# Experts stage of a fused embedding kernel: output products ahead of the inner transposes, gated products ahead of the result sum, page table in four parts

## The chip, the cores and the metric

The kernel runs on one NeuronCore of a Trainium2 chip. The metric is the device time of one execution in microseconds (us); the lower the better. The engines have short names in the profile: PE is TensorE's matrix multiplier and PEld its weight loads, DVE is VectorE, ACT is ScalarE, POOL is GpSimd, SP is the engine that issues the plain DMAs. A semaphore is the only thing that orders one engine against another; within one engine the instructions run in the order in which the program lists them.

## The reference, cut to what matters

The reference tokenises 64 samples (an attention over 4x4 windows of an image, and a text field), mixes the tokens with a linear attention, and ends with a mixture of experts. Only the last part is touched by the change:

```python
logits = jnp.einsum('bsd,de->bse', x, gate_w) + gate_b          # 16 experts
probs = jax.nn.softmax(logits, axis=-1)
top_probs, top_idx = jax.lax.top_k(probs, 2)
top_probs = top_probs / jnp.sum(top_probs, axis=-1, keepdims=True)
dispatch = jnp.sum(jax.nn.one_hot(top_idx, n_experts) * top_probs[..., None], axis=-2)
h1 = jnp.einsum('bsd,edh->bseh', x, w1)                          # 64 -> 128
h2 = jnp.einsum('bsd,edh->bseh', x, w2)
hidden = jax.nn.silu(h1) * h2
expert_out = jnp.einsum('bseh,eho->bseo', hidden, w3)            # 128 -> 64
out = h + jnp.einsum('bseo,bse->bso', expert_out, dispatch)
```

Each of 64 x 384 = 24,576 tokens has two experts out of 16.

## The kernel before, in words

The kernel runs five stages one after the other: constants, text, windows, mixing and experts. The mixing stage sorts every token into a page: 128 token rows that share the same pair of experts. There are 320 pages in HBM. A page row holds the residual sum (64 numbers), the normalised token in fp16, its number in the output, a code that says which two experts, and two gates.

The function `experts` works through the pages in 160 groups of two pages (J = 2). Each engine has its own program; in all of them `body(g, ...)` is the share of one step, and the same `run` calls it for g from -1 to 161. The flags say what a step does: `nxt` prepares group g+1, `cur` works on group g, `prev` on group g-1, `old` on group g-2. So four groups are in flight at a time. The first steps are written out, the middle ones are a loop of eight steps (u = 0 to 7), the last ones are written out again.

What one group passes through, with the names that the profile shows:

- SP loads the two pages into `x_rows` (eight slots, used in turn).
- PE transposes the tokens into `p_x` (line 1637), DVE copies them to `xt` (1696).
- PE multiplies by w1 and w2 of the two experts of both pages into `p_h` (1630, eight matmuls).
- ACT makes silu of one half, `act` (1674). DVE multiplies it by the other half and by the gate into `hid` (1709, four instructions): these are the gated products.
- PE transposes the gated products into `p_ht` (1643, four): the inner transposes. ACT copies them to `hid_t` (1670).
- PE multiplies by w3 into `p_y` (1654, eight records): the output products. There is one buffer `p_y`.
- DVE adds the residual into `y` (1702): the result sum. POOL scatters the rows of `y` to the output (1724, two indirect DMAs).

The order of the work is written by hand as the order of these pieces in each engine's `body`. Two waits matter here. In PE's body the output products of group g-2 wait for `y_done` at g-2, which is the result sum of group g-3, because it must have read `p_y` before `p_y` is written again. The inner transposes of group g-1 wait for `hid_done` at g, which is the gated products of group g-1.

Which experts a page has is a table, `chosen`, that DVE makes from the codes of the pages (`table`, lines 1682 to 1687): one reduction, then two small instructions. PE reads the table into registers (`experts_of`, line 1611). The first 16 entries come from one small DMA. The other 304 come from a second one, issued after the first eight loads of pages; their table is made in DVE's body at g = -1. PE runs 50 matmuls without a use (`warm_up`, 1607) ahead of the first real work of the stage.

Of the kernel before, what the change touches and what calls it, by code (L numbers as in the profile page):

```python
# [22 lines left out]
FP32 = mybir.dt.float32  # L23
FP16 = mybir.dt.float16
# [4 lines left out]
ALU = mybir.AluOpType  # L29
# [3 lines left out]
C = 64  # L33
P = 128
# [21 lines left out]
PAGES = DUOS + (B * TOK - DUOS) // (P - STEP_T)  # L56
PAGES += -PAGES % 2
ROW = 132
ROW_X, ROW_NO, ROW_CODE, ROW_GATE = C, 2 * C, 2 * C + 1, 2 * C + 2
# [10 lines left out]
def wait(engine, sem, value):  # L70

    if isinstance(value, int) and value <= 0:
        return
    engine.wait_ge(sem, value)  # L74
# [21 lines left out]
def columns(parts):  # L96
    at, out = 0, {}
    for name, n in parts:
        out[name] = (at, at + n)
        at += n  # L100
    return out, at
# [65 lines left out]
W_AT, W_N = columns(W_PARTS)  # L167
# [1368 lines left out]
def experts(nc, n):  # L1536

    with ExitStack() as ctx:
        def sb(name, shape, dt=FP32):
            return ctx.enter_context(nc.sbuf_tensor(name, shape, dt))  # L1540
# [4 lines left out]
        J = PER_GROUP  # L1545
        GROUPS_E = PAGES // J
        SLOTS = 8
        FIRST = J * SLOTS
        SEEN = STEP_T + 2
        rows = sb("x_rows", [P, SLOTS, J, ROW], U32)  # L1550
        xt = sb("xt", [P, 2, J, P], FP16)
        page_codes = sb("page_codes", [1, PAGES, SEEN], U32)
        code_top = sb("code_top", [1, PAGES], I32)
# [3 lines left out]
        hid_t = sb("hid_t", [P, 2, 2 * J, P])  # L1557
        y = sb("y", [P, SLOTS, J, C])
        p_h = [bank(f"p_h{k}", 2) for k in range(2)]
        p_ht = [bank(f"p_ht{k}") for k in range(2)]  # L1560
        p_x, p_y = bank("p_x"), bank("p_y")
        p_xt = p_x[:, 0:J * P // 2].bitcast(FP16)
# [3 lines left out]
        s = {name: n.sem("x_" + name) for name in names.split()}  # L1566
        rows_in = [n.sem(f"x_rows_in{k}") for k in range(SLOTS)]
        y_sent = [n.sem(f"x_y_sent{k}") for k in range(SLOTS)]
        out_rows = n.out.rearrange("b t c -> (b t) c")
        page_rows = n.pages.rearrange("(g j p) w -> g p j w", j=J, p=P)  # L1570
        page_heads = n.pages.rearrange("(o g p) w -> o g p w", o=1, p=P)[:, :, 0:SEEN, ROW_CODE]
        ident16 = n.h[:, F16_AT["ident16"][0]:F16_AT["ident16"][1]]
        ident = n.f[:, F32_AT["ident"][0]:F32_AT["ident"][1]]

        with nc.Block() as block:
# [25 lines left out]
            @block.tensor  # L1601
            def _(pe):
                mm = nc.tensor.matmul

                def warm_up(times):
                    for _ in range(times):
                        mm(p_y[:, 0:256], ident16, n.h[:, 0:256], start=True, stop=True)

                def experts_of(u, i):
                    at = bass.ds(FIRST * i + J * u, J) if not isinstance(i, int) else slice(FIRST * i + J * u, FIRST * i + J * u + J)  # L1610
                    return nc.values_load_multi_w_load_instructions(chosen[0:1, at, :].rearrange("o j e -> o (j e)"), engines=[mybir.EngineType.PE],
                                                                    min_val=0, max_val=E_N - 1, skip_runtime_bounds_check_because="chosen by a table of expert numbers")[1]

                loaded = {}
                warm_up(40)

                def body(g, u, i, nxt, cur, prev, old):
                    v = u % 2
                    un, i_n = (u + 1) % SLOTS, i + 1 if u == SLOTS - 1 else i
                    if nxt and not cur:  # L1620
                        warm_up(10)
                        pe.wait_ge(s["top_first"], 1)
                    if cur and u == 0:
                        loaded[0] = experts_of(0, i)
                    if cur:
                        pe.wait_ge(s["x_copied"], g + 1)
                        wait(pe, s["hid_done"], g - 1)
                        for je, e in enumerate(loaded[u]):
                            for part in range(2):
                                last = mm(p_h[v][:, 2 * P * je:2 * P * je + 2 * P], xt[:, v, je // 2, :],  # L1630
                                          n.w12[:, bass.ds(e, 1), part, :, :].rearrange("p o w h -> p (o w h)"), start=(part == 0), stop=(part == 1))
                        last.then_inc(s["h_ready"], 1)
                    if nxt:
                        pe.wait_ge(rows_in[un], 16 * (i_n + 1))
                        wait(pe, s["x_copied"], g + 1)
                        for j in range(J):
                            last = nc.tensor.transpose(p_xt[:, P * j:P * j + P], rows[:, un, j, ROW_X:ROW_X + C].bitcast(FP16), ident16)  # L1637
                        last.then_inc(s["x_turned"], 1)
                    if prev:
                        pe.wait_ge(s["hid_done"], g)  # L1640
                        wait(pe, s["t_copied"], g - 2)
                        for je in range(2 * J):
                            last = nc.tensor.transpose(p_ht[1 - v][:, P * je:P * je + P], hid[:, 1 - v, je, :], ident)  # L1643
                        last.then_inc(s["t_ready"], 1)
                    if nxt and cur and u < SLOTS - 1:
                        loaded[u + 1] = experts_of(u + 1, i)
                    if isinstance(g, int) and g == SLOTS - 1:
                        pe.wait_ge(s["top_rest"], 1)
                    if old:
                        before = loaded[u - 2] if u >= 2 else experts_of((u - 2) % SLOTS, i - 1)  # L1650
                        pe.wait_ge(s["t_copied"], g - 1)
                        wait(pe, s["y_done"], g - 2)
                        for je, e in enumerate(before):
                            last = mm(p_y[:, P * (je // 2):P * (je // 2) + P], hid_t[:, v, je, :],  # L1654
                                      n.w[:, bass.ds(e * C + W_AT["w3"][0], C)].unsqueeze(1).broadcast_to([P, 2, C]),
                                      start=(je % 2 == 0), stop=(je % 2 == 1))
                        last.then_inc(s["y_ready"], 1)

                run(pe, body)

            @block.scalar
# [16 lines left out]
            @block.vector  # L1678
            def _(dve):
                V = nc.vector  # L1680

                def table(part, loaded_sem, top_sem):
                    dve.wait_ge(loaded_sem, 16)
                    V.tensor_reduce(code_top[:, part], page_codes[:, part, :], X, ALU.max).then_inc(top_sem[0], 1)  # L1684
                    dve.wait_ge(top_sem[0], 1)
                    V.tensor_scalar(chosen[:, part, 0], code_top[:, part], E_N - 1, None, ALU.bitwise_and)
                    V.tensor_scalar(chosen[:, part, 1], code_top[:, part], 4, None, ALU.logical_shift_right).then_inc(top_sem[1], 1)

                table(slice(0, FIRST), s["codes_first"], (s["max_first"], s["top_first"]))

                def body(g, u, i, nxt, cur, prev, old):
                    v = u % 2
                    if nxt:
                        dve.wait_ge(s["x_turned"], g + 2)  # L1694
                        wait(dve, s["h_ready"], g)
                        V.tensor_copy(xt[:, 1 - v, :, :].rearrange("p j t -> p (j t)"), p_xt).then_inc(s["x_copied"], 1)  # L1696
                    if nxt and not cur:
                        table(slice(FIRST, PAGES), s["codes_rest"], (s["max_rest"], s["top_rest"]))
                    if old:
                        uo = (u - 2) % SLOTS  # L1700
                        dve.wait_ge(s["y_ready"], g - 1)
                        V.tensor_tensor(y[:, uo, :, :], p_y[:, 0:J * P].rearrange("p (j k c) -> p j k c", j=J, k=2)[:, :, 0, :],  # L1702
                                        rows[:, uo, :, 0:C].bitcast(FP32), ALU.add).then_inc(s["y_done"], 1)
                    if cur:
                        dve.wait_ge(s["silu_done"], g + 1)
                        wait(dve, s["t_ready"], g - 1)
                        for je in range(2 * J):
                            at = ROW_GATE + je % 2
                            last = V.scalar_tensor_tensor(hid[:, v, je, :], by_expert(p_h[v])[:, je, 1, :], rows[:, u, je // 2, at:at + 1].bitcast(FP32),  # L1709
                                                          act1[:, v, je, :], ALU.mult, ALU.mult)  # L1710
                        last.then_inc(s["hid_done"], 1)

                run(dve, body)

# [70 lines left out]
```

## Time and profile before

| what | value |
|---|---|
| three timed runs | 2235.66, 2243.88, 2244.47 us, median 2243.88 |
| the profiled execution | 2236.95 us |
| its span, first to last instruction | 2235.2 us (so 1.75 us lie around it) |
| mean granted TensorE clock | 0.95 |
| busy share of the span | PE 84%, PEld 51%, DVE 74%, ACT 57%, POOL 53% |
| the experts stage | from about 1661 us to the end at 2235 us |
| instructions of the experts stage | gated products 640, output products 1280, result sums 160, scatters 320 |

The stage of experts is a quarter of the time. The busy shares of the whole span mix five stages with different limits; the numbers that say something about the change are those of this stage, shown further below. A number such as `x4` in a row is a count of instructions that were merged into it, and what stands in brackets at its end is how long the engine sat idle ahead of it and what released it.

### The profile page before, as it was taken

What the parts mean: (1) busy time and instruction counts of PE and PEld (TensorE: products, weight loads), DVE (VectorE), ACT (ScalarE), POOL (GpSimd) and SP (SyncE); (2) the same over time, 40 slices, a digit from 0 to 9 for tenths busy, and PEclk for the clock granted to TensorE, in tenths of its full rate; (3) what the DMA queues carried; (4) which work ended last, traced back from release to release, by engine and by line L of the source; (5) the groups of instructions that cost most, each with busy time, mean ns of one, the idle gap of its engine ahead of it and who ended that gap; (6) DMA issues with size and microseconds to landing.
All of it is one profiled execution on the core that took longest, in us unless ns stands there. A gap on an engine that the chain in (4) does not pass through costs nothing. (4 is left out here: it accounts for less than half of the span.)

```text
span 2235.2 us, 42987 instructions
## 1 busy us (share of the span) xinstructions
PE 1885.0 (84%) x11012; PEld 1147.9 (51%) x11013; DVE 1644.2 (74%) x4901; ACT 1267.0 (57%) x2317; POOL 1192.3 (53%) x1420
## 2 busy tenths in 40 slices
PE   4888689999999999999678888888627888888886
PEld 2555533333333333333256676666526666666665
DVE  5999869999999999999637777777614444444443
ACT  3888757676777777767456666666402333333332
POOL 0000066767676767676204666666644555555555
PEclk9888789999999999999889999999759999999999
DMA  8655312222222222222000000000121222222211
GB/s 188 136 131 127 117 38 77 93 75 94 75 94 75 94 75 94 75 94 75 0 1 15 28 28 29 28 28 27 33 45 42 52 50 51 55 56 55 54 46 23
DMA packets 122220, 143.80 MB, mean 64 GB/s; under 512 B 16974, under 2 KB 103873, under 8 KB 113808
## 3 DMA queue, kind: packets, MB, share of 16 engines
q1 hardware_dynamic: 105744, 123.37, 20.2%
q0 software_dynamic: 16384, 19.37, 2.7%
q8 instruction: 37, 0.61, 0.1%
q14 instruction: 55, 0.45, 0.1%
HBM read 101.73 MB, written 45.09 MB: 66 GB/s over the span
## 5 line engine op out<-in xcount | busy, mean ns | idle before, releaser
L1724 POOL DMA_INDIRECT out_h<-y,x_rows x320 | 314.4, 983 | 262.2 <-DVE y L1702 199.5
L1670 ACT ACTIVATE hid_t<-p_ht 128x512 f32<-128x512 f32 x160 | 95.5, 597 | 380.2 <-PE p_ht L1643 380.2
L982 POOL TENSOR_TENSOR tree<-xs 128x1024 f32<-128x1024 f32 x64 | 164.7, 2573 | 253.1 <-POOLq L79 253.1
L815 PE MATMUL p_kv<-xs,wv 128*128 128x512 f32 x512 | 262.6, 595 | 0.0
L1702 DVE TENSOR_TENSOR y<-p_y,x_rows 128x128 f32<-128x128 f32 x160 | 46.7, 292 | 291.7 <-PE p_y L1654 291.7
L779 PE MATMUL p_kv<-xs,wk 128*128 128x512 f32 x512 | 233.0, 598 | 0.0
L1479 POOL DMA_INDIRECT pages<-rows,place_i x192 | 194.7, 1014 | 67.8 <-issue 67.2
L1654 PE MATMUL p_y<-w,hid_t 128*128 x1280 | 182.7, 284 | 30.9 <-issue 23.2
L854 ACT ACTIVATE w_wide<-p_w 128x512 f32<-128x512 f32 x256 | 152.2, 595 | 70.8 <-PE p_w L801 62.1
L1654 PEld LDWEIGHTS p_y<-w,hid_t 128*128 128x128 f32 x1280 | 155.0, 190 | 62.9 <-issue 62.8
L1630 PE MATMUL p_h<-w,xt 128*128 x1280 | 170.4, 275 | 15.8 <-DVE xt L1696 10.3
L1709 DVE SCALAR_TENSOR_TENSOR hid<-p_h,x_rows,act 128x128 f32<-128x128 f32 x640 | 178.9, 342 | 1.7 <-ACT act L1674 1.7
L922 DVE TENSOR_TENSOR qk<-p_kv,qs 128x512 f32<-128x512 f32 x256 | 165.3, 683 | 10.0 <-PE p_kv L779 2.4
L951 DVE TENSOR_TENSOR wv_prod<-p_kv,w_wide 128x512 f32<-128x512 f32 x256 | 169.4, 685 | 1.0 <-PE p_kv L815 1.0
L912 DVE TENSOR_REDUCE agg<-wv_prod 128x32 f32<-128x512 f32 x256 | 166.1, 670 | 2.3
L998 POOL TENSOR_TENSOR ex_rstd<-ex,rstd 128x512 f32<-128x512 f32 x64 | 81.3, 1270 | 154.8 <-ACT ex L868 154.8
L1643 PE MATMUL p_ht<-f,hid 128*128 128x128 f32 x640 | 105.4, 288 | 61.8 <-DVE hid L1709 61.7
L1630 PEld LDWEIGHTS p_h<-w,xt 128*128 128x128 f16 x1280 | 124.8, 97 | 37.3 <-issue 19.5
L779 PEld LDWEIGHTS p_kv<-xs,wk 128*128 128x128 f32 x512 | 93.1, 192 | 93.8 <-issue 63.5
L849 ACT ACTIVATE squares<-xs 128x2048 f32<-128x2048 f32 x64 | 127.1, 1987 | 0.0
L801 PE MATMUL p_w<-w_parts,h 128*128 128x512 f16 x256 | 98.8, 386 | 19.4 <-ACT w_wide L854 15.9
L1643 PEld LDWEIGHTS p_ht<-f,hid 128*128 128x128 f32 x640 | 67.5, 141 | 86.9 <-DVE hid L1709 86.4
(285 smaller groups left out, 4533.6 us busy)
## 6 DMA issues: line engine op xcount, KB each, us to landing
xs<-in_x SPq DMA_DIRECT2D x64, 1024.0 KB, 5.0
pages<-pad SPq DMA_DIRECT2D x16, 1320.0 KB, 9.3
x_rows<-pages SPq DMA_DIRECT2D x160, 132.0 KB, 2.2
out_h<-y,x_rows POOLq DMA_INDIRECT x320, 2.2
ids<-in_ids SPq DMA_DIRECT2D x16, 256.0 KB, 5.2
pos<-in_pos SPq DMA_DIRECT2D x16, 256.0 KB, 3.4
pages<-rows,place_i POOLq DMA_INDIRECT x192, 2.3
raw<-in_w SPq DMA_DIRECT2D x4, 512.0 KB, 11.9
```

The costliest lines, as they stand in the source:

```text
L779: mm(p_kv[c % 3][:, :], n.wk[:, :], window_order(xs[:, u, px[c]]), start=True, stop=True).then_inc(s["k_ready"], 1)
L815: mm(p_kv[(c + 1) % 3][:, :], n.wv[:, :], window_order(xs[:, uv, px[c]]), start=True, stop=True).then_inc(s["v_ready"], 1)
L912: V.tensor_reduce(chunk_windows(agg[:, :], c), wv[:, c % 2, :].rearrange("p (col row k) -> p col row k", col=16, row=2), X, ALU.add).then_ ...
L922: V.tensor_tensor(qk[:, c, :].rearrange("p (col row k) -> p col row k", col=16, row=2), p_kv[c % 3][:, :].rearrange("p (col row k) -> p co ...
L951: V.tensor_tensor(wv[:, c % 2, :], p_kv[(c + 1) % 3][:, :], w_wide[:, c % 2, :], ALU.mult).then_inc(s["wv_done"], 1)
L982: G.tensor_tensor(tree1[:, :].rearrange("p (y rowx) -> p y rowx", y=8), xs[:, un, :].rearrange("p (y h rowx) -> p y h rowx", h=2, rowx=128 ...
L1479: G.indirect_dma_start(out=n.pages, out_offset=bass.IndirectOffsetOnAxis(ap=place_i[:, (u - 8) % 4, r:r + 1], axis=0), in_=rows[:, (u - 8) ...
L1630: last = mm(p_h[v][:, 2 * P * je:2 * P * je + 2 * P], xt[:, v, je // 2, :], n.w12[:, bass.ds(e, 1), part, :, :].rearrange("p o w h -> p (o ...
L1643: last = nc.tensor.transpose(p_ht[1 - v][:, P * je:P * je + P], hid[:, 1 - v, je, :], ident)
L1654: last = mm(p_y[:, P * (je // 2):P * (je // 2) + P], hid_t[:, v, je, :], n.w[:, bass.ds(e * C + W_AT["w3"][0], C)].unsqueeze(1).broadcast_ ...
L1709: last = V.scalar_tensor_tensor(hid[:, v, je, :], by_expert(p_h[v])[:, je, 1, :], rows[:, u, je // 2, at:at + 1].bitcast(FP32), act1[:, v, ...
L1724: nc.gpsimd.indirect_dma_start(out=out_rows, out_offset=bass.IndirectOffsetOnAxis(ap=rows[:, uo, j, ROW_NO:ROW_NO + 1], axis=0), in_=y[:, ...
```

## The change

PE's body: the output products (group g-2) now stand before the inner transposes (group g-1); before, they stood after them and after the reading of the expert numbers. DVE's body: the gated products (group g) now stand before the result sum (group g-2); before, after it. The waits themselves are the same ones. The table of the other 304 entries is made in four parts of 76, in DVE's bodies of g = 3 to 6, at their ends; PE waits for all four at the end of its body of g = 7. Of the 50 warm-up matmuls 24 stay: 16 ahead of the first token transposes and 8 behind them.

```diff
@@ PE @@
-                warm_up(40)
+                warm_up(16)
...
                     if nxt and not cur:
-                        warm_up(10)
+                        pe.wait_ge(rows_in[un], 16 * (i_n + 1))
+                        for j in range(J):
+                            last = nc.tensor.transpose(p_xt[:, P * j:P * j + P], rows[:, un, j, ROW_X:ROW_X + C].bitcast(FP16), ident16)
+                        last.then_inc(s["x_turned"], 1)
+                        warm_up(8)
                         pe.wait_ge(s["top_first"], 1)
...
-                    if nxt:
+                    if nxt and cur:
                         pe.wait_ge(rows_in[un], 16 * (i_n + 1))
-                        wait(pe, s["x_copied"], g + 1)
+                        pe.wait_ge(s["x_copied"], g + 1)
...
+                    if old:
+                        chosen_e = loaded[u - 2] if u >= 2 else experts_of((u - 2) % SLOTS, i - 1)
+                        pe.wait_ge(s["t_copied"], g - 1)
+                        wait(pe, s["y_done"], g - 2)
+                        for je, e in enumerate(chosen_e):
+                            last = mm(p_y[...], hid_t[:, v, je, :], ...)
+                        last.then_inc(s["y_ready"], 1)
                     if prev:
                         pe.wait_ge(s["hid_done"], g)
                         wait(pe, s["t_copied"], g - 2)
...
                     if isinstance(g, int) and g == SLOTS - 1:
-                        pe.wait_ge(s["top_rest"], 1)
-                    if old:
-                        before = loaded[u - 2] if u >= 2 else experts_of((u - 2) % SLOTS, i - 1)
-                        pe.wait_ge(s["t_copied"], g - 1)
-                        wait(pe, s["y_done"], g - 2)
-                        ...
+                        pe.wait_ge(s["top_rest"], REST_PARTS)
@@ DVE @@
                         V.tensor_copy(xt[:, 1 - v, :, :].rearrange("p j t -> p (j t)"), p_xt).then_inc(s["x_copied"], 1)
-                    if nxt and not cur:
-                        table(slice(FIRST, PAGES), s["codes_rest"], (s["max_rest"], s["top_rest"]))
-                    if old:
-                        uo = (u - 2) % SLOTS
-                        dve.wait_ge(s["y_ready"], g - 1)
-                        V.tensor_tensor(y[:, uo, :, :], ...).then_inc(s["y_done"], 1)
                     if cur:
                         dve.wait_ge(s["silu_done"], g + 1)
...
                         last.then_inc(s["hid_done"], 1)
+                    if old:
+                        uo = (u - 2) % SLOTS
+                        dve.wait_ge(s["y_ready"], g - 1)
+                        V.tensor_tensor(y[:, uo, :, :], ...).then_inc(s["y_done"], 1)
+                    if isinstance(g, int) and REST_AT <= g < REST_AT + REST_PARTS:
+                        k = g - REST_AT
+                        table(slice(FIRST + REST * k, FIRST + REST * (k + 1)), s["codes_rest"], (s["max_rest"], s["top_rest"]), k)
```

DVE in the loop of eight steps, its first step and the start of the second, before the change (`xt` is the copy for g+1, `y` the sum of g-2, `hid` the products of g):

```order
L1696 COPY xt<-p_x 128x256
L1701 REGISTER_ALU
L1702 TENSOR_TENSOR y<-p_y,x_rows 128x128
L1705 REGISTER_ALU
L1709 SCALAR_TENSOR_TENSOR hid<-p_h,x_rows,act 128x128 x4
L1694 REGISTER_ALU
L1696 COPY xt<-p_x 128x256
```

The same place of DVE after the change:

```order
L1702 COPY xt<-p_x 128x256
L1704 REGISTER_ALU
L74 REGISTER_ALU
L1708 SCALAR_TENSOR_TENSOR hid<-p_h,x_rows,act 128x128 x4
L1714 TENSOR_TENSOR y<-p_y,x_rows 128x128
L1700 REGISTER_ALU
L1702 COPY xt<-p_x 128x256
```

The four `hid` instructions have moved ahead of the one `y` instruction of the same step; nothing is added or removed.

PE in the loop, the third step (u = 2), from the token transposes `p_x` of g+1 on, before the change (`p_ht` is group g-1, `p_y` group g-2; an ISA row sets an address from a register):

```order
L1637 MATMUL p_x<-h,x_rows 128x128 x2
L1643 MATMUL p_ht<-f,hid 128x128 x4
L1611 ISA
L1611 TENSOR_LOAD chosen
L1654 ISA
L1654 MATMUL p_y<-w,hid_t 128x128
```

The same place of PE after the change:

```order
L1643 MATMUL p_x<-h,x_rows 128x128 x2
L1650 ISA
L1650 MATMUL p_y<-w,hid_t 128x128
...
L1658 MATMUL p_ht<-f,hid 128x128 x4
L1613 ISA
L1613 TENSOR_LOAD chosen
L1632 REGISTER_ALU
L1636 ISA
L1636 MATMUL p_h<-w,xt 128x256
```

All the `p_y` instructions of the step have moved ahead of the `p_ht` transposes, and the reading of the expert numbers now stands between `p_ht` and the `p_h` of the next step.

PE at the start of the stage, before the change:

```order
L1607 MATMUL p_y<-h 128x256 x50
L1637 MATMUL p_x<-h,x_rows 128x128 x2
L1611 TENSOR_LOAD chosen
L1630 ISA
L1630 MATMUL p_h<-w,xt 128x256
```

And after it:

```order
L1609 MATMUL p_y<-h 128x256 x16
L1625 MATMUL p_x<-h,x_rows 128x128 x2
L1609 MATMUL p_y<-h 128x256 x8
L1613 TENSOR_LOAD chosen
L1636 ISA
L1636 MATMUL p_h<-w,xt 128x256
```

The first token transposes have moved ahead of the last eight warm-up matmuls, and 26 of these matmuls are gone.

## Rows read from the trace of the kernel before

**Rows 1.** Waits, 1730 to 2170 us: who waited for whom, us in total, times, longest.

```profile
DVE y L1702 <- PE p_y L1654: 236.3, 129, 2.3
```

**Rows 2.** Windows, one loop stretch: length, busy PE, PEld, DVE, ACT, POOL, PEclk, DMA.

```profile
1730.00:1785.00 55.00, 44.90 (x355) 36.45 (x355) 24.61 (x96) 17.52 (x33) 31.52 (x33) 1.00 0.21 53
```

**Rows 3.** Timeline of one step: start, us, engine, line, operation [idle before <-releaser].

```profile
1911.43 1.16 PE L1654 MATMUL p_y<-w,hid_t 128*128 x8
1912.43 1.03 PE L1630 MATMUL p_h<-w,xt 128*128 x8
1912.63 0.29 DVE L1702 TENSOR_TENSOR y<-p_y,x_rows 128x128 f32<-128x128 f32 x1 [1.78 <-PE p_y L1654]
1912.83 1.12 DVE L1709 SCALAR_TENSOR_TENSOR hid<-p_h,x_rows,act 128x128 f32<-128x128 f32 x4
1913.87 0.28 DVE L1696 COPY xt<-p_x 128x256 f16<-128x256 f16 x1
1914.01 0.66 PE L1643 MATMUL p_ht<-f,hid 128*128 128x128 f32 x4 [0.43 <-DVE hid L1709]
1914.70 0.60 ACT L1670 ACTIVATE hid_t<-p_ht 128x512 f32<-128x512 f32 x1 [2.22 <-PE p_ht L1643]
1914.74 1.16 PE L1654 MATMUL p_y<-w,hid_t 128*128 x8
```

**Rows 4.** Timeline, the first step of the loop.

```profile
1923.75 0.65 PE L1643 MATMUL p_ht<-f,hid 128*128 128x128 f32 x4
1924.52 0.60 ACT L1670 ACTIVATE hid_t<-p_ht 128x512 f32<-128x512 f32 x1 [2.12 <-PE p_ht L1643]
```

**Rows 5.** Timeline, the start of the stage.

```profile
1668.95 0.29 DVE L1696 COPY xt<-p_x 128x256 f16<-128x256 f16 x1 [5.15 <-PE p_x L1637]
1669.38 1.22 PE L1630 MATMUL p_h<-w,xt 128*128 x8 [0.47 <-DVE xt L1696]
1670.64 0.60 ACT L1674 ACTIVATE act<-p_h 128x512 f32<-128x512 f32 x1 [8.36 <-PE p_h L1630]
1676.98 2.67 DVE L1684 TENSOR_REDUCE code_top<-page_codes 1x304 int32<-1x2432 uint32 x1 [7.74 <-DMA page_codes<-pages]
1680.35 1.10 DVE L1709 SCALAR_TENSOR_TENSOR hid<-p_h,x_rows,act 128x128 f32<-128x128 f32 x4
1682.45 1.06 PE L1643 MATMUL p_ht<-f,hid 128*128 128x128 f32 x4
1683.31 1.92 PE L1630 MATMUL p_h<-w,xt 128*128 x8
1683.55 0.60 ACT L1670 ACTIVATE hid_t<-p_ht 128x512 f32<-128x512 f32 x1 [12.32 <-PE p_ht L1643]
1684.05 0.59 ACT L1674 ACTIVATE act<-p_h 128x512 f32<-128x512 f32 x1
1684.67 1.13 DVE L1709 SCALAR_TENSOR_TENSOR hid<-p_h,x_rows,act 128x128 f32<-128x128 f32 x4 [1.68 <-ACT act L1674]
1687.76 1.12 DVE L1709 SCALAR_TENSOR_TENSOR hid<-p_h,x_rows,act 128x128 f32<-128x128 f32 x4
```

**Rows 6.** Timeline, the end of the stage.

```profile
2222.15 1.12 DVE L1709 SCALAR_TENSOR_TENSOR hid<-p_h,x_rows,act 128x128 f32<-128x128 f32 x4
2225.71 1.15 PE L1654 MATMUL p_y<-w,hid_t 128*128 x8 [0.59 <-DVE y L1702]
2230.82 0.98 POOL L1724 DMA_INDIRECT out_h<-y,x_rows  x1 [0.30 <-issue]
```

**Rows 7.** Windows in the text stage; columns as in rows 2.

```profile
180.00:190.00 10.00, 8.82 (x77) 6.20 (x74) 9.83 (x30) 7.89 (x9) 0.00 (x0) 0.97 0.41 72
200.00:210.00 10.00, 7.65 (x33) 5.48 (x32) 9.90 (x25) 7.88 (x12) 0.00 (x0) 0.66 0.59 147
```

**Rows 8.** Timeline of PE in those windows, after two idle stretches.

```profile
187.94 1.50 PE L475 MATMUL p_ctx<-w,hidden 128*128 128x2 f32 x12 [1.18 <-ACT hidden L528]
202.36 0.80 PE L475 MATMUL p_ctx<-w,hidden 128*128 128x2 f32 x3 [2.35 <-ACT hidden L528]
```

More of the change, by code:

```diff
@@ L1549, in experts @@
         SEEN = STEP_T + 2
+        REST_AT, REST_PARTS = 3, 4
+        REST = (PAGES - FIRST) // REST_PARTS
         rows = sb("x_rows", [P, SLOTS, J, ROW], U32)
@@ L1638, in body @@
                         last.then_inc(s["x_turned"], 1)
+                    if old:
[3 more added lines that the diff above has]
+                        for je, e in enumerate(chosen_e):
+                            last = mm(p_y[:, P * (je // 2):P * (je // 2) + P], hid_t[:, v, je, :],
+                                      n.w[:, bass.ds(e * C + W_AT["w3"][0], C)].unsqueeze(1).broadcast_to([P, 2, C]),
+                                      start=(je % 2 == 0), stop=(je % 2 == 1))
+                        last.then_inc(s["y_ready"], 1)
                     if prev:
@@ L1647, in body @@
                     if isinstance(g, int) and g == SLOTS - 1:
-                        pe.wait_ge(s["top_rest"], 1)
-                    if old:
-                        before = loaded[u - 2] if u >= 2 else experts_of((u - 2) % SLOTS, i - 1)
-                        pe.wait_ge(s["t_copied"], g - 1)
-                        wait(pe, s["y_done"], g - 2)
[L1653 to L1657, printed above, removed]
+                        pe.wait_ge(s["top_rest"], REST_PARTS)
                 run(pe, body)
@@ L1680, in _, with table @@
                 V = nc.vector
-                def table(part, loaded_sem, top_sem):
+                def table(part, loaded_sem, top_sem, before=0):
                     dve.wait_ge(loaded_sem, 16)
                     V.tensor_reduce(code_top[:, part], page_codes[:, part, :], X, ALU.max).then_inc(top_sem[0], 1)
-                    dve.wait_ge(top_sem[0], 1)
+                    dve.wait_ge(top_sem[0], before + 1)
                     V.tensor_scalar(chosen[:, part, 0], code_top[:, part], E_N - 1, None, ALU.bitwise_and)
@@ L1696, in body @@
                         V.tensor_copy(xt[:, 1 - v, :, :].rearrange("p j t -> p (j t)"), p_xt).then_inc(s["x_copied"], 1)
-                    if nxt and not cur:
-                        table(slice(FIRST, PAGES), s["codes_rest"], (s["max_rest"], s["top_rest"]))
-                    if old:
-                        uo = (u - 2) % SLOTS
-                        dve.wait_ge(s["y_ready"], g - 1)
-                        V.tensor_tensor(y[:, uo, :, :], p_y[:, 0:J * P].rearrange("p (j k c) -> p j k c", j=J, k=2)[:, :, 0, :],
-                                        rows[:, uo, :, 0:C].bitcast(FP32), ALU.add).then_inc(s["y_done"], 1)
                     if cur:
@@ L1711, in body @@
                         last.then_inc(s["hid_done"], 1)
+                    if old:
+                        uo = (u - 2) % SLOTS
+                        dve.wait_ge(s["y_ready"], g - 1)
+                        V.tensor_tensor(y[:, uo, :, :], p_y[:, 0:J * P].rearrange("p (j k c) -> p j k c", j=J, k=2)[:, :, 0, :],
+                                        rows[:, uo, :, 0:C].bitcast(FP32), ALU.add).then_inc(s["y_done"], 1)
+                    if isinstance(g, int) and REST_AT <= g < REST_AT + REST_PARTS:
+                        k = g - REST_AT
+                        table(slice(FIRST + REST * k, FIRST + REST * (k + 1)), s["codes_rest"], (s["max_rest"], s["top_rest"]), k)
                 run(dve, body)
```

## The prediction, made before the changed kernel was run

> **What bounds the kernel now.** I read the windows first. In a stretch of the loop the clock is at its upper level (1.00), PE is busy 44.90 of 55 us and DVE 24.61 [rows 2]: no engine is full, so something goes round in a circle. The list of waits says what: DVE waited 236.3 us in 129 steps for the output products ahead of the result sum [rows 1]. The timeline of one step closes the circle [rows 3]. Output products start at 1911.43, the result sum at 1912.63 (1.20 later), the gated products at 1912.83 (0.20 later), the inner transposes at 1914.01 (1.18 later, PE having sat idle 0.43), and the next output products at 1914.74 (0.73 later). 1.20 + 0.20 + 1.18 + 0.73 = 3.31 us a step: every hop of it is a wait or a queue, and nothing else sets the time. Over the stage: the gated products of group 2 start at 1687.76 [rows 5], those of group 159 at 2222.15 [rows 6], so 534.39 us for 157 steps, 3.404 us each; the 0.09 over 3.31 are the expert numbers that PE reads twice in some steps.
>
> **The moved instructions.** The change cuts this circle where it is drawn (DVE's gated products no longer stand behind the result sum, nor the inner transposes before the output products), so the question is what circle is closed instead. Follow the waits, which are the same. The output products of group g-2 wait for the result sum of g-3. That sum now stands in DVE's step g-1 behind the gated products of g-1. The inner transposes of g-1 stand on PE behind those output products. So in one step: gated products of g-1, sum of g-3, output products of g-2, inner transposes of g-1, ACT's copy of them, ACT's silu of g, gated products of g. Before, the sum of g-3 came ahead of the gated products of g-1, and the transposes did not stand behind the output products. The two moves, each harmless by itself, put the output products in a row with the gated products and ACT, which had been beside them. Priced from the rows:
>
> Gated products to the next instruction of DVE: 1912.83 to 1913.87, 1.04 [rows 3]. The sum: 0.29 [rows 3]. Its semaphore to PE's next matmul: the copy at 1668.95 ends at 1669.24 and PE starts at 1669.38, 0.14 [rows 5]; as low as 0.06 where the gated products end at 1913.95 and the transposes start at 1914.01 [rows 3], as high as 0.26 at the end, where a sum ran up to 2225.45 and PE started at 2225.71 (that one may have waited for its expert numbers too) [rows 6]. I take 0.14. Output products to the next matmul: 1911.43 to 1912.43, 1.00 [rows 3]. Transposes to ACT's copy: 0.69 from a standing start [rows 3], 0.77 when they come straight behind other matmuls, 1923.75 to 1924.52 [rows 4]. With the 1.00 I take 0.69, as the pipe's own delay is then counted once; as the load of a weight is pulled ahead, 0.1 less is possible, and 0.08 more by rows 4. Copy to silu: 1683.55 to 1684.05, 0.50; silu to gated products: 1684.05 to 1684.67, 0.62 [rows 5].
>
> 1.04 + 0.29 + 0.14 + 1.00 + 0.69 + 0.50 + 0.62 = 4.28 us a step, between 4.10 and 4.48. Against 3.404 that is 0.876 more; times 157 steps 137.5 us more, between 109 and 169.
>
> What lies beside it: PE is busy 44.90 of 55 us [rows 2], 2.78 us of each 3.404, so about 1.5 us of each 4.28 will be idle on PE, ahead of the output products, and the double readings of expert numbers (0.09 a step on the mean) vanish in it. POOL's 31.52 of 55 us [rows 2] are 1.95 us a step, covered. The transposes no longer make PE wait for the gated products (0.43 [rows 3]): that stall goes, but only because PE gets to them later.
>
> **The page table and the warm-up.** Before, the token products of group 0 start at 1669.38, and then everything stands until the reduction of 304 entries, which starts at 1676.98 when its DMA has landed, runs 2.67, and the two small instructions are done; the gated products of group 0 start at 1680.35 [rows 5]. With the table at step 3 group 0 goes on: silu 1.26 behind the token products (1669.38 to 1670.64 [rows 5]) and the gated products 0.62 behind that, 1671.26. That is 9.1 us gained at the least, if the stage's first products start no earlier. 26 warm-up matmuls less are worth up to 3.3 us more (eight matmuls of their width take 1.03 us [rows 3]), unless the first pages have not landed by then. I take 10.5. From group 0 to group 2 it was 7.41 us with the lower clock; a circle without the output products (1.18 + 0.69 + 0.50 + 0.62 = 2.99) gives 5.98 for two at the upper clock. I take half of the 1.4 and less, 0.5. Together 11, between 8 and 13.5. The four parts of the table cost a quarter of 2.67 each and two short instructions, about 1.1 us on DVE behind the sum, where DVE has 4.28 - 1.33 = 2.9 us to the next gated products and only a copy of 0.28 to do: nothing. The wait of PE at step 7 finds the last part made.
>
> **The end.** Before, from the gated products of 159 to the last scatter's start 2230.82 - 2222.15 = 8.67, with scatters queued on POOL [rows 6]. After, POOL has no queue: result sum of 159 about 5.1 after its gated products, first scatter some 1.1 later, the second 1.3 after: 7.5. One us less.
>
> **The sum.** 2236.95 + 137.5 - 11 - 1 = 2362.4, against the profiled execution's own 2236.95; the median of the three runs shown, 2243.88, is 0.3% above it, and I leave that difference in the range. Forecast 2362 us, 5.6% slower.
>
> **The clock, and a rule that speaks against.** After a 1.18 us pause of PE the clock was 0.97 over ten microseconds, after one of 2.35 us it was 0.66 [rows 7, 8]. The pause that I expect, 1.5 us in each step, lies between, nearer to the first, and the work around it is denser than in the text stage; so I take the upper level of 2.4 GHz. At the lower one (1.2 GHz) the same eight matmuls take 1.92 rather than 1.03 us, and transposes to copy 1682.45 to 1683.55, 1.10 rather than 0.69 [rows 3, 5]: 0.89 + 0.41 = 1.3 us a step more. The Trainium skill, page "TensorE: Matmul & The Clock Gate", section "A second HAM failure mode: psum-queue depth-cycling", says that short pauses of PE between groups of matmuls, if frequent, can make the clock swing between its levels and cost throughput. In this trace no row of this stage shows such swings (0.43 us pauses, clock 1.00 [rows 2, 3]); by that rule the step would be between 4.28 and 5.58 us.
>
> **The rivals.**
> - The clock falls. Place: PE's pause ahead of the output products. It decides if the pauses of 1.5 us count as the 2.35 us one did. Price 1.3 us a step at most, 157 steps, 204 us: 2566; half of the time 2464. Against it, the windows after 1.18 us. Chance 0.07.
> - Faster: the sum and the output products stay off the path, and the circle is gated products, transposes, copy, silu: 2.99 us a step. Place: PE's wait for the result sum. It needs the sum of g-3 to be over before the gated products of g-1 begin, or PE to pass the output products by. 2236.95 - 157 x 0.414 - 12 = 2160. For it: it is what the waits of DVE [rows 1] make one look for. Against it: DVE and PE each keep their order, and the sum stands behind. Chance 0.04.
> - The change does only half: the step stays near 3.4 us because the new circle overlaps more than the starts in the rows let me see, and only the start gains: 2236.95 - 12 = 2225. Chance 0.02, half of it faster by over 0.5% and half within.
> - A milder form of the forecast, a step of 3.7 to 4.0 us where hops overlap (2271 to 2318): 0.05.
> - The forecast, 4.10 to 4.48 us a step: 0.82.
>
> **How the numbers follow.** The forecast's own range is 2331 to 2397. The clock is reached only in part, the milder case too: 2320 to 2405. 0.5%, or 11 us, is what a measurement of this kernel can tell from no change. Slower 0.82 + 0.07 + 0.05 = 0.94, faster 0.04 + 0.01 = 0.05, within 0.5% 0.01.
>
> **What would show it.** Right: in the loop, result sums that start right behind the gated products and no longer wait for PE; output products that PE begins about 1.47 us after the gated products, having waited for the result sum; a step of 4.28 us with no difference between the eight; gated products that wait for silu; gated products of group 0 near 1670 and no gap until group 1; PEclk 1.00. Wrong: a step under 4 us, a clock under 1.00 in the loop, or DVE waiting for output products as before.

## The result and the profile after

The changed kernel takes 2379.05 us, median of four runs (2374.06 to 2379.95), against 2240.63 us before (2235.66 to 2244.47). The ratio is 1.0615, with a 95% interval from 1.0585 to 1.0644: 6% slower, as forecast in sign and nearly in size (2362 us). The profiled execution took 2378.84 us, its span is 2377.0 us.

The waits of the loop, 1730 to 2310 us of the changed kernel (engine and line, what it waited for, us in total, times, longest):

```profile
ACT hid_t L1676 <- PE p_ht L1658: 439.1, 133, 4.6
DVE hid L1708 <- ACT act L1680: 381.2, 133, 4.1
...
PE p_y L1650 <- DVE y L1714: 202.5, 132, 1.8
```

The wait of [rows 1], DVE's for the output products, is gone from the list. In its place stands the opposite one: PE waits 202.5 us for the result sum, and DVE 381.2 us for silu. One step of the changed kernel (start, us, engine, line, operation):

```profile
1995.37 1.13 DVE L1708 SCALAR_TENSOR_TENSOR hid<-p_h,x_rows,act 128x128 f32<-128x128 f32 x4 [2.81 <-ACT act L1680]
1996.41 0.28 DVE L1714 TENSOR_TENSOR y<-p_y,x_rows 128x128 f32<-128x128 f32 x1
1996.95 1.15 PE L1650 MATMUL p_y<-w,hid_t 128*128 x8 [1.65 <-DVE y L1714]
1997.94 0.60 PE L1658 MATMUL p_ht<-f,hid 128*128 128x128 f32 x4
1998.58 0.60 ACT L1676 ACTIVATE hid_t<-p_ht 128x512 f32<-128x512 f32 x1 [3.24 <-PE p_ht L1658]
1999.07 0.59 ACT L1680 ACTIVATE act<-p_h 128x512 f32<-128x512 f32 x1
1999.70 0.61 DVE L1708 SCALAR_TENSOR_TENSOR hid<-p_h,x_rows,act 128x128 f32<-128x128 f32 x2 [2.81 <-ACT act L1680]
```

This is the circle of the prediction, hop by hop (compare [rows 3]): 1.04 from the gated products to the sum, 0.28 for the sum, 0.26 to the output products, 0.99 to the transposes, 0.64 to ACT's copy, 0.49 to silu, 0.63 to the next gated products. The sum is 4.33 us. PE stands still 1.65 us ahead of the output products.

The start of the stage, where [rows 5] had a hole of ten microseconds:

```profile
1666.53 1.04 PE L1636 MATMUL p_h<-w,xt 128*128 x8
...
1668.23 1.12 DVE L1708 SCALAR_TENSOR_TENSOR hid<-p_h,x_rows,act 128x128 f32<-128x128 f32 x4 [0.23 <-ACT act L1680]
...
1674.21 1.12 DVE L1708 SCALAR_TENSOR_TENSOR hid<-p_h,x_rows,act 128x128 f32<-128x128 f32 x4 [1.67 <-ACT act L1680]
...
1679.78 0.76 DVE L1690 TENSOR_REDUCE code_top<-page_codes 1x76 int32<-1x608 uint32 x1
```

The gated products of group 0 start at 1668.23 instead of 1680.35, those of group 2 at 1674.21 instead of 1687.76. A part of the table is a reduction of 0.76 us behind the sum, and the step in which it stands is 4.33 us like the others.

The windows of the loop and PE around a slow step (windows: length, busy PE, PEld, DVE, ACT, POOL, PEclk, DMA share, GB/s):

```profile
1745.00:1800.00 55.00, 34.48 (x281) 28.52 (x278) 19.77 (x78) 13.02 (x24) 24.38 (x25) 1.00 0.16 41
...
1940.00:2000.00 60.00, 39.95 (x302) 32.64 (x300) 20.07 (x80) 15.20 (x28) 27.13 (x28) 0.94 0.16 43
...
1984.02 1.91 PE L1636 MATMUL p_h<-w,xt 128*128 x8
1986.96 2.07 PE L1650 MATMUL p_y<-w,hid_t 128*128 x8 [0.82 <-DVE y L1714]
```

PE was busy 44.90 of 55 us before [rows 2] and is now busy 34.48. Most steps run at the upper level of the clock; a few run at the lower one, and there the same eight matmuls take 1.91 rather than 1.14 us. Three steps of the 157 after group 2 took 5.66 us, one 5.53, one at the very end 5.51, three more between 4.54 and 4.91; over 4.33 these eight make 7.5 us together. Steps at the turn of the loop, one of each eight, take 4.39 us.

**The time, added up.** From the gated products of group 2 to those of group 159: 1674.21 to 2362.87, 688.66 us, 4.386 a step, against 534.39 before: 154.3 more. Up to group 2: 13.6 less (0.5 more of stages ahead included). From group 159 to the end of the span: 14.13 against 13.05, 1.1 more. 154.3 - 13.6 + 1.1 = 141.8 us, the difference of the two spans.

### The profile page after: what moved, and what is told of

Read it like the earlier page. It is cut to its first block and busy times, and to the rows that moved or that the text cites. A ratio compares the mean times of both kernels' runs of the same rounds, so it can differ in the third digit from the quotient of the medians.

```text
span 2377.0 us, 42925 instructions
## 1 busy us (share of the span) xinstructions
PE 1886.5 (79%) x10986; PEld 1153.5 (49%) x10987; DVE 1642.2 (69%) x4910; ACT 1267.9 (53%) x2317; POOL 1194.7 (50%) x1420
## 5 line engine op out<-in xcount | busy, mean ns | idle before, releaser
L1650 PE MATMUL p_y<-w,hid_t 128*128 x1280 | 190.9, 292 | 247.2 <-DVE y L1714 246.4
L1650 PEld LDWEIGHTS p_y<-w,hid_t 128*128 128x128 f32 x1280 | 160.3, 195 | 274.9 <-issue 274.9
L1636 PE MATMUL p_h<-w,xt 128*128 x1280 | 187.7, 285 | 3.6 <-issue 3.0
L1012 POOL TENSOR_TENSOR w_parts<-weight,w_hi 128x512 f16<-128x512 f32 x64 | 74.0, 1156 | 58.3 <-ACT w_hi L883 58.3
L1658 PE MATMUL p_ht<-f,hid 128*128 128x128 f32 x640 | 99.7, 280 | 0.0
L815 PEld LDWEIGHTS p_kv<-xs,wv 128*128 128x128 f32 x512 | 93.7, 193 | 7.5 <-issue 0.9
```

The source lines that it names most:

```text
L815: mm(p_kv[(c + 1) % 3][:, :], n.wv[:, :], window_order(xs[:, uv, px[c]]), start=True, stop=True).then_inc(s["v_ready"], 1)
```

## The experiments

Each ratio is to runs of the kernel before that were made beside it on the same chip. Step means are taken, as above, from the gated products of group 2 to those of group 159.

### Each half of the reordering by itself

E1 keeps DVE's order of before and moves only PE's output products ahead of the transposes. E2 keeps PE's order of before and moves only DVE's gated products ahead of the sum. Both have the old table and warm-up.

```diff
@@ E1, PE; DVE as before @@
+                    if old:   # output products of g-2
                     if prev:  # inner transposes of g-1
-                    if old:
@@ E2, DVE; PE as before @@
-                    if old:   # result sum of g-2
                     if cur:   # gated products of g
+                    if old:
```

> The kernel before with PE's order alone changed: output products ahead of the inner transposes; DVE's order, the page table and the warm-up as before. Theory (the closed circle needs both moves): with the result sum ahead of the gated products on DVE, the sum of g-3 is over before the gated products of g-1 begin, so the output products of g-2 no longer stand between gated products and transposes. What is left is gated products, transposes, copy, silu: 1.18 + 0.69 + 0.50 + 0.62 = 2.99 us a step, about 2240 - 157 x 0.41 = 2176 us, faster than both kernels. Rival (the output products ahead of the transposes cost by themselves, since PE gets to the transposes later): a step of 3.8 us or so, half of the loss, some 2300 us.

> The kernel before with DVE's order alone changed: gated products ahead of the result sum. Theory: the output products of g-2 wait for the sum of g-3 behind the gated products of g-1, ready 1.04 + 0.29 + 0.26 = 1.59 us after these begin, but PE has the transposes and the expert numbers to do until 1.18 + 0.39 + 0.33 = 1.90; the wait is hidden. Circle again 2.99 us a step, about 2176 us. Rival (the sum behind the gated products costs by itself): a step longer than 3.4 us, over 2240 us.

Measured: E1 2196.41 us, ratio 0.9814 (0.9798 to 0.9830), step 3.149. E2 2188.38 us, ratio 0.9787 (0.9770 to 0.9805), step 3.075. Each half alone makes the kernel 2% faster; together they make it 6% slower. One step of E1, then one of E2:

```profile
1813.82 1.13 DVE L1711 SCALAR_TENSOR_TENSOR hid<-p_h,x_rows,act 128x128 f32<-128x128 f32 x4 [1.26 <-ACT act L1676]
1813.98 1.15 PE L1646 MATMUL p_y<-w,hid_t 128*128 x8
1815.00 0.66 PE L1654 MATMUL p_ht<-f,hid 128*128 128x128 f32 x4
1815.17 0.29 DVE L1704 TENSOR_TENSOR y<-p_y,x_rows 128x128 f32<-128x128 f32 x1
1815.70 0.60 ACT L1672 ACTIVATE hid_t<-p_ht 128x512 f32<-128x512 f32 x1 [1.91 <-PE p_ht L1654]
1816.19 0.59 ACT L1676 ACTIVATE act<-p_h 128x512 f32<-128x512 f32 x1
1816.82 1.13 DVE L1711 SCALAR_TENSOR_TENSOR hid<-p_h,x_rows,act 128x128 f32<-128x128 f32 x4 [1.35 <-ACT act L1676]
```

```profile
1813.86 1.13 DVE L1706 SCALAR_TENSOR_TENSOR hid<-p_h,x_rows,act 128x128 f32<-128x128 f32 x4 [1.47 <-ACT act L1676]
1814.91 0.28 DVE L1712 TENSOR_TENSOR y<-p_y,x_rows 128x128 f32<-128x128 f32 x1
1815.05 0.65 PE L1645 MATMUL p_ht<-f,hid 128*128 128x128 f32 x4
1815.74 0.60 ACT L1672 ACTIVATE hid_t<-p_ht 128x512 f32<-128x512 f32 x1 [1.91 <-PE p_ht L1645]
1815.78 1.15 PE L1656 MATMUL p_y<-w,hid_t 128*128 x8
1816.23 0.59 ACT L1676 ACTIVATE act<-p_h 128x512 f32<-128x512 f32 x1
1816.86 1.12 DVE L1706 SCALAR_TENSOR_TENSOR hid<-p_h,x_rows,act 128x128 f32<-128x128 f32 x4 [1.47 <-ACT act L1676]
```

In both, the step is 3.00 us: gated products, transposes 1.18 or 1.19 later, copy 0.70 or 0.69, silu 0.49, gated products 0.63. In E1 the output products run beside the gated products, 0.16 behind their start; in E2 they run beside ACT. Only with both moves do they stand in the row. Both were about 0.5 to 1% above the 2176 expected, because I had left the double readings of expert numbers out: the worst step of each eight takes 3.9 to 4.0 us in E1 and 3.4 to 3.5 in E2, while most others stay between 2.99 and 3.2. The rivals, that one of the moves costs by itself, fall: neither kernel is slower than the one before.

### Both halves, with the old start; the start alone

```diff
@@ E3: changed kernel, but @@
-                warm_up(16)
+                warm_up(40)
...
+                    if nxt and not cur:
+                        table(slice(FIRST, PAGES), s["codes_rest"], ...)
-                    if isinstance(g, int) and REST_AT <= g < REST_AT + REST_PARTS:
-                        table(...)
@@ E4: changed kernel, but PE's and DVE's orders of before @@
```

> The changed kernel with the page table and the warm-up of before: both orders, nothing else. Theory: the loop as in the changed kernel, 4.33 us a step, and the start 12 us longer: 2391 us. Rival (the parts of the table or the shorter warm-up carry part of the loss): 2379 or less.

> The kernel before with the table in four parts and the shorter warm-up alone. Theory: the loop as before, 3.404 us a step, and the start 12 us shorter: 2228 us. Rival: the parts of the table delay the first groups as much as the wait did: 2240 us.

Measured: E3 2392.04 us, ratio 1.0687 (1.0663 to 1.0712), step 4.370. E4 2230.25 us, ratio 0.9964 (0.9950 to 0.9978), step 3.409. The loss is the orders' alone, and the start gives back some of it: 13 us by the medians of E3 and the changed kernel (measured at different times), and in E4's profile 14.2 us by the start of group 2's gated products (1673.52 against 1687.76), of which 7 are left in its medians. E4's profiled execution was the fastest of its five: 2223.56 us at a mean granted clock of 0.954, against 2225.93 to 2231.61 at 0.952 to 0.949 for the others, so most of the other seven is in the spread of its executions. In which stage they lost it no profile shows.

### The wait that closes the circle, taken away by a second buffer

```diff
@@ E5: changed kernel, but @@
-        p_ht = [bank(f"p_ht{k}") for k in range(2)]
-        p_x, p_y = bank("p_x"), bank("p_y")
+        p_ht = [bank("p_ht0")] * 2
+        p_x, p_y2 = bank("p_x"), [bank(f"p_y{k}") for k in range(2)]
...
-                        wait(pe, s["y_done"], g - 2)
+                        wait(pe, s["y_done"], g - 3)
-                        wait(pe, s["t_copied"], g - 2)
+                        wait(pe, s["t_copied"], g - 1)
```

> The changed kernel with a second buffer for the output products: p_y in two banks used in turn, so that the output products of g-2 wait for the result sum of g-4 and not of g-3; to make room, the inner transposes use one bank instead of two and wait for one copy more (g-2 instead of g-3), which is long done then. Both orders stay. Theory: the wait for the sum is what closes the long circle; without it the circle is 2.99 us, the double readings of expert numbers add some 0.1, so 3.1 us a step against 4.39: 2379 - 157 x 1.29 = 2176 us. Rival (the orders themselves are serial, whatever the buffer): the time stays at 2379.

Measured: 2187.10 us, ratio 0.9770 (0.9752 to 0.9788), step 3.162. Same orders, 192 us less than the changed kernel. Its step:

```profile
1903.61 1.13 DVE L1709 SCALAR_TENSOR_TENSOR hid<-p_h,x_rows,act 128x128 f32<-128x128 f32 x4 [1.50 <-ACT act L1681]
1903.86 1.15 PE L1651 MATMUL p_y<-w,hid_t 128*128 x8
1904.66 0.28 DVE L1715 TENSOR_TENSOR y<-p_y,x_rows 128x128 f32<-128x128 f32 x1
1904.85 0.60 PE L1659 MATMUL p_ht<-f,hid 128*128 128x128 f32 x4
```

The output products start 0.25 us behind the gated products and no longer behind the sum; the sum still comes behind the gated products, and hurts nobody. So the orders as such are not what is slow; it is that one wait on one buffer, which only these two orders together make long.

### PE's pause and its first 0.10 us

E8 puts five matmuls without use into the pause. E12 leaves the pause empty and moves only a wait that has long been met, `t_copied`, from the output products to the token transposes just ahead. In the last steps, which have no token transposes (`nxt` false), the wait stays where it was.

```diff
@@ E8 @@
                         pe.wait_ge(s["t_copied"], g - 1)
+                        for _ in range(5):
+                            mm(p_ht[1 - v][:, 0:256], ident16, n.h[:, 0:256], start=True, stop=True)
                         wait(pe, s["y_done"], g - 2)
@@ E12 @@
                         pe.wait_ge(s["x_copied"], g + 1)
+                        if old:
+                            pe.wait_ge(s["t_copied"], g - 1)
                         for j in range(J):
...
-                        pe.wait_ge(s["t_copied"], g - 1)
+                        if not nxt:
+                            pe.wait_ge(s["t_copied"], g - 1)
                         wait(pe, s["y_done"], g - 2)
```

> The changed kernel with five matmuls without use (128x256, fp16, 0.55 us at the upper clock) on PE in its pause, ahead of the wait for the result sum, into the bank that the inner transposes write next. Theory: the pause is waiting, so filling it costs no time; and the steps of 5.66 us at the lower clock (four or five of 160, 7 us in all) go, as the pause falls from 1.6 to 1.1 us: 2372 us, PEclk 1.00 throughout the loop. Rival (PE's work sets the step, the clock has nothing to do with pauses): 157 x 0.55 = 86 us more, 2465, or 2379 with the same slow steps.

Measured: 2356.68 us, ratio 1.0528 (1.0505 to 1.0552), step 4.245. More work on PE, 22 us less time. The filler costs nothing, so the pause is waiting; but the gain is three times what I had expected from the clock. The plain step is 4.22 us, not 4.33. Rows of E8:

```profile
1998.69 0.28 DVE L1716 TENSOR_TENSOR y<-p_y,x_rows 128x128 f32<-128x128 f32 x1
...
1999.13 1.15 PE L1652 MATMUL p_y<-w,hid_t 128*128 x8 [0.87 <-DVE y L1716]
```

The sum ends at 1998.97 and the output products start 0.16 us later; in the changed kernel it was 0.26. That was open, and E12 was made for it.

> The changed kernel with PE's wait for the copy of the transposes (t_copied) moved from the output products to the token transposes just ahead of them; the wait for the result sum stays where it is. It asks where the 0.10 us a step came from that the filler saved besides the clock: 4.22 us a plain step rather than 4.33, all of it between the end of the result sum and the start of the output products (0.16 rather than 0.26 us). Theory A (with two waits on one instruction PE works off the second one after the first has come, though it has long been met): a plain step of 4.22 us without any filler, about 2379 - 17 = 2362 us, and the slow-clock steps stay. Theory B (PE starts later after a long pause than after a short one): 4.33 us a step and 2379 us, as the pause is as long as before.

Measured: 2357.28 us, ratio 1.0538 (1.0513 to 1.0563), step 4.245, plain steps 4.22. Rows of E12:

```profile
1995.37 0.28 DVE L1717 TENSOR_TENSOR y<-p_y,x_rows 128x128 f32<-128x128 f32 x1
...
1995.81 1.16 PE L1653 MATMUL p_y<-w,hid_t 128*128 x8 [1.45 <-DVE y L1717]
...
1900.00:2000.00 100.00, 64.01 (x515) 52.34 (x513) 36.39 (x144) 25.94 (x48) 46.23 (x47) 1.00 0.16 43
```

With a pause of 1.45 us and no filler the hop is 0.16 us. Theory A stands: it is the second wait, not the length of the pause. Two more places in the traces say so. At its first wait for a sum the changed kernel has a pause of 1.46 us and a hop of 0.26 us, while E12 has a pause of 1.67 us in one step of each eight and a hop of 0.15. And in the last steps of E12, where the wait for the copy is back on the output products, the hop is 0.26 again. The changed kernel, then E12 twice:

```profile
1675.25 0.28 DVE L1714 TENSOR_TENSOR y<-p_y,x_rows 128x128 f32<-128x128 f32 x1
1675.79 1.15 PE L1650 MATMUL p_y<-w,hid_t 128*128 x8 [1.46 <-DVE y L1714]
...
1970.04 0.28 DVE L1717 TENSOR_TENSOR y<-p_y,x_rows 128x128 f32<-128x128 f32 x1
1970.47 1.16 PE L1653 MATMUL p_y<-w,hid_t 128*128 x8 [1.67 <-DVE y L1717]
...
2334.65 0.28 DVE L1717 TENSOR_TENSOR y<-p_y,x_rows 128x128 f32<-128x128 f32 x1
2335.19 1.04 PE L1653 MATMUL p_y<-w,hid_t 128*128 x7 [1.86 <-DVE y L1717]
```

Why a met wait costs this is not shown, and not every second wait does. In the kernel before, the inner transposes start 0.05 to 0.06 us behind the end of the gated products [rows 3] with two waits ahead of them; there the met wait is listed last and not first. And in the step at the turn of the loop the changed kernel's own hop is 0.16.

Against the expectation the slow steps went too: in all six windows of 100 us from 1700 to 2300 the clock is 1.00, where the changed kernel had 0.95 to 1.00. So the clock's part in E8 cannot be put down to the filler. What PE did before the clock fell is the same in two traces. In the loop of the changed kernel it fell six times, each time within 1.4 us of the end of the longest pause of the eight steps (1.80 to 1.82 us); in E3, with the same loop, it fell five times behind pauses of 1.78 to 1.81. Twelve of the eighteen such pauses of the changed kernel (1.79 to 1.83 us) had no fall behind them. The longest in E12's loop is 1.67 us, and none fell there; the clock fell in E12's last steps, behind the pause of 1.86 us above (0.81 over 2330 to 2340 us). Whether the length of the pause decides it is not shown.

### The next circle: silu ahead of the copy on ACT

In the circle of 2.99 us silu stands behind ACT's copy only because ACT's program lists it there. Three kernels turn the two round: E11 with DVE's new order and PE's old, E7 with PE's new and DVE's old, E10 with both new and two buffers; E9 is E11 without it. All have the new start.

```diff
@@ ACT: E7, E10, E11 @@
+                    if cur:   # silu of g
                     if prev:  # copy of the transposes of g-1
-                    if cur:
```

> The changed kernel with PE's order put back: DVE's new order, table in parts, shorter warm-up. Theory: the step of the DVE order alone (3.075 us, 2188 us) and the start 12 us shorter: 2177 us. Rival (the gain of the start is hidden once the steps are shorter): 2188.

> The same (DVE's new order, PE's old one, new start) with ACT's order changed as well: silu of g ahead of the copy of the transposes of g-1. Theory: in the circle of 2.99 us (gated products, transposes, copy, silu) silu stands behind the copy only by ACT's order; with silu first no such circle is left and PE's own work sets the step, 0.89 + 0.87 + 0.2 + 0.39 + 0.31 = 2.66 and the double readings, 2.8 us: about 2135 us. POOL needs 2.57 us a step. Rival (another wait of the same length takes its place): 3.07 us a step, 2177.

> The other half (PE's new order, DVE's old one, new start) with ACT's order changed, silu of g ahead of the copy of the transposes of g-1. Theory: as with DVE's half, PE's work alone sets the step, 2.66 and the double readings; with PE's new order the reading of the numbers stands between transposes and token products: 2.8 to 2.9 us, 2135 to 2150 us. Rival (with the sum ahead of the gated products, output products, sum, gated products and transposes close a circle over two steps, (1.20 + 0.20 + 1.18 + 1.0) / 2 = 1.8, or some wait of 3 us): if a wait of 3 us, 2190 us.

> The changed kernel with two buffers for the output products and silu first on ACT: both new orders kept, neither circle left. Theory: PE's work sets the step as in the other silu-first kernels, 2.8 to 2.9 us, 2135 to 2150 us; no better than with one buffer. Rival (the second buffer frees something more): under 2130 us.

| kernel | median us | ratio to before (95%) | step us |
|---|---|---|---|
| E9, DVE's order, new start | 2173.80 | 0.9719 (0.9695 to 0.9743) | 3.080 |
| E11, as E9, silu first | 2138.64 | 0.9551 (0.9532 to 0.9569) | 2.849 |
| E7, PE's order, silu first | 2133.45 | 0.9536 (0.9520 to 0.9552) | 2.852 |
| E10, both, two buffers, silu first | 2136.72 | 0.9540 (0.9516 to 0.9564) | 2.847 |

All are within 4 us of what was expected. PE in a step of E7:

```profile
1906.48 1.15 PE L1650 MATMUL p_y<-w,hid_t 128*128 x8
...
1907.47 0.60 PE L1658 MATMUL p_ht<-f,hid 128*128 128x128 f32 x4
...
1907.90 1.14 PE L1636 MATMUL p_h<-w,xt 128*128 x8
...
1908.90 0.27 PE L1643 MATMUL p_x<-h,x_rows 128*128 128x128 f16 x2
...
1909.14 1.15 PE L1650 MATMUL p_y<-w,hid_t 128*128 x8
```

PE goes from one piece to the next with no row that waits, 2.66 us from output products to output products. That is PE's own work in a plain step (the means above it hold the readings of expert numbers), and there the three kernels, whose orders differ, meet within 0.3%. They beat both kernels; E7 is 4.6% faster than before. The rival for E10, that a second buffer frees something more than E7 and E11 have with one, falls. Both orders with one buffer and silu first were not run, so whether silu first alone would open the long circle, of which it is a member too, is open.

## Why the prediction was right, and where it was off

- **What closed the circle.** Right: the circle was put together from the order of the programs and the hops of [rows 3], and after the change it stands hop by hop in the trace. E1, E2 and E5 each take one member out of it and each falls back to a plain step of 3.0 us (means 3.08 to 3.16), so it is shown and not only argued.
- **The step, 4.28 us.** Off in one hop: I took 0.14 us from the result sum to the output products, read from the start of the stage, where the token products had a single wait ahead of them. It measured 0.26, the upper end of my bounds, and E12 showed that the wait for the copy makes the difference. The transposes to the copy were 0.64 instead of 0.69, other hops within 0.02. 4.33 in place of 4.28 is 8 us over 157 steps. "No difference between the eight" missed as well: the one at the turn of the loop takes 4.39.
- **The clock.** I put the main forecast at the upper level and gave the lower one a chance of its own. Both happened: 149 of 157 steps at the full pace, eight not, 7.5 us in all and not the 102 to 204 of that rival. A clock under 1.00 in the loop, which I had named as a sign of being wrong, did show (0.95 to 0.98 in five of six windows of 100 us). I had one pause of 1.5 us for all steps; the trace has 1.55 to 1.65 in most and 1.8 in one of eight, and the falls come behind the latter. The window that I read for the 1.18 us pause [rows 7] lies mostly ahead of it; from 185 to 200 us, where the pause stands and behind it, the clock was 1.00, which says the same. The Trainium skill, page "TensorE: Matmul & The Clock Gate", section "A second HAM failure mode: psum-queue depth-cycling", warned that frequent short pauses make the clock swing; the trace agrees that it swings (0.94 over 1940 to 2000 us), and puts the price at 0.3% of the time.
- **The start, 11 us less.** It was 13.6 to group 2, just past the upper bound of 13.5. The first pages had landed in time, so the shorter warm-up gained too: group 0's gated products came at 1668.23, 12.1 us earlier, where I had 1671.26 as the latest. And from group 0 to group 2 it took 5.98 us, the two steps of 2.99 that I had worked out, of whose gain of 1.4 us I had counted only 0.5.
- **The end, 1 us less.** Wrong in sign: 1.1 us more. The last scatter starts 9.84 us behind the gated products of group 159 (2362.87 to 2372.71), where I had 7.5. Two things were left out, of some 1.2 us each. One is the clock: from the output products to their sum it took 2.1 us at the lower level (1.2 at the upper, [rows 3]), and the last scatters waited for the sum. The other is POOL, which I had taken to have no queue. In E8, where the clock held up to the last output products, the last sum is over at 2347.14 (2346.85 + 0.29), but six scatters of 1.29 us each stand in a row on POOL from 2343.68 on, and the last one starts 8.67 us behind the gated products (2341.45), just as before the change. The changed kernel, then E8:

```profile
2364.45 2.07 PE L1650 MATMUL p_y<-w,hid_t 128*128 x8 [2.73 <-DVE y L1714]
2366.55 0.29 DVE L1714 TENSOR_TENSOR y<-p_y,x_rows 128x128 f32<-128x128 f32 x1 [2.37 <-PE p_y L1650]
2371.43 0.98 POOL L1731 DMA_INDIRECT out_h<-y,x_rows  x1 [1.43 <-DVE y L1714]
...
2350.12 0.98 POOL L1733 DMA_INDIRECT out_h<-y,x_rows  x1 [0.30 <-issue]
```

- **The sum.** 125.5 us were forecast, 141.8 measured between the spans: 8 from the hop, 7.5 from the clock in the loop, 2 from the end, 1 from the steps at the turn of the loop (4.39 us), less 2.6 from the start, with the rest in rounding. The step lies inside its bounds of 4.10 to 4.48 us.
- **The faster rival, 2160 us.** It named the price of this circle without the output products, 2.99 us. That is what E1, E2 and E5 do; it needed one of the two moves, or a second buffer, and not both moves on one.

## What to carry to other kernels

When engines keep their own order and share single buffers, judge a move by the circles it closes, not by the wait it removes: list the waits, walk from an instruction until you come back to it, and add the hops. Two moves that each take 0.3 us out of a plain step of 3.31 added 1.0 us to it together. Once the circle is known, look for the member that is in it only by the order of a program (here silu behind a copy on ACT, worth 35 us), and stop when one engine's own work fills the step.

## What the runs showed of the hardware that I had not expected

- A wait that has long been met, listed ahead of the one that PE really waits for, cost 0.10 us a step at the output products: 0.26 against 0.15 to 0.16 us from the end of the result sum to the first output product (E12, and E8 with the filler between the two waits). By the plain steps (4.33 to 4.22) it is worth 17 us over 157 of them, of the 22 between the two medians (2379.05 to 2357.28). Moved to the token transposes, which nobody waits for, it was free. It is not a price of every second wait: the inner transposes have two as well and start 0.05 to 0.06 us behind what they wait for.
- The clock fell in a loop whose pauses are 1.55 to 1.65 us long in most steps and 1.79 to 1.83 in one of each eight: six times, each behind one of the long ones, and once more in the last steps behind a pause of 1.87 us. In E12's loop, with pauses of up to 1.67 us, it did not fall. That is one trace of E12, and two of the longer pauses (this one and E3's).
